# Other work between the links of dependent chains, and one query pass beside the layer norms

## The diff under test

It reorders events in four places. The first projections' chain gets the next block's key projections and weight products between its links. In node 0 the query passes of blocks 0 and 1 move between the key and value blocks, and that of block 2 ahead of slot 0; in slot 0 the keys of node 1 come first. The bridge gets node 2's first key pass between its links, and the key passes of node 2 go one slot earlier. In node 5 the query pass of block 3 moves from slot 20 into slots 21 and 22, beside the layer norms; the norms' rounded copies for L >= 4 go to the part of Wr that the last query-edge weight held, since NB and qE stay in use. The output weight of node 5 has one key for all four blocks, so it is loaded once.

```diff
@@ -121,17 +121,15 @@
 
 def first_node():
 
+
     out = []
     for b in range(4):
         out += [(("e0", b, m), 8) for m in range(CH)] + [(("qst", 0, b), 0)]
-    for b in range(4):
-        out += heads_pass("kh", 0, b, []) + [(("stk", 0, b), 0)]
-        out += [(("cvt", 0), 0)] if b == 1 else []
-    for b in range(4):
-        out += [(("vh", 0, b, t, ns), 8) for t in range(4) for ns in range(2)] + [(("stv", 0, b), 0)]
-        out += [(("cvt", 1), 0)] if b == 0 else [(("cvt", 2), 0)] if b == 2 else []
-    q0, q1 = heads_pass("qh", 0, 0, []), heads_pass("qh", 0, 1, [])
-    return out + q0 + [(("km", 0), 1), (("cvt", 3), 0)] + q1[:1] + weave(neg_chain(4, 1), q1[1:])
+    kh = [heads_pass("kh", 0, b, []) + [(("stk", 0, b), 0)] for b in range(4)]
+    vh = [[(("vh", 0, b, t, ns), 8) for t in range(4) for ns in range(2)] + [(("stv", 0, b), 0)] for b in range(4)]
+    qh = [heads_pass("qh", 0, b, []) for b in range(3)]
+    out += kh[0] + kh[1] + [(("cvt", 0), 0)] + qh[0] + kh[2] + kh[3] + vh[0] + [(("cvt", 1), 0), (("km", 0), 1)] + qh[1] + vh[1]
+    return out + weave(neg_chain(4, 2), vh[2]) + [(("cvt", 2), 0)] + vh[3] + [(("cvt", 3), 0)] + qh[2]
 
 
 def finish(s):
@@ -146,30 +144,38 @@
 
     s = 4 * c + qb
     pc, pq = divmod(s - 1, 4)
-    late = neg_chain(4 + 4 * c + 2, 2) if qb == 1 and c else []
+    late = neg_chain(4 + 4 * c + 2, 1 if c == 5 else 2) if qb == 1 else []
     if c == 5:
         tot, rec, hl, bc = finish(s - 1)
-        out = tot + GAP + rec + GAP + hl + GAP + weave(bc, GAP * 4)
+        gap = [(("gap",), 3)] if pc == 4 else GAP
+        out = tot + gap + rec + gap + hl + gap + weave(bc, gap * 4)
         wo = [(("wo", pc, pq, m), 8) for m in range(CH)]
         out += wo[:1] + weave(late, wo[1:])
         if pc == 4:
             out += GAP + [(("qe", 5, pq, m), 8) for m in range(CH)] + [(("qst", 5, pq), 0)] + GAP
-            out += heads_pass("qh", 5, pq, GAP)
+        elif pq == 2:
+            out += last_norms(2)
         else:
-            out += last_norms(pq)
+            heads = [(("qh", 5, 3, m), 8) for m in range(4 * pq, 4 * pq + 4)]
+            norms = last_norms(pq)
+            if pq == 0:
+                out += weave(norms, heads)
+            else:
+                cut = norms.index((("st1", 7), 8))
+                out += weave(norms[:cut], heads) + [(("qn", 5, 3, 1), 2)] + norms[cut:cut + 2] + weave(neg_chain(27, 1), norms[cut + 2:cut + 14]) + norms[cut + 14:]
         return out
     n = c + 1
-    kh = heads_pass("kh", n, qb, [])
+    kq = qb + 1 if n == 2 else qb
+    kh = heads_pass("kh", n, kq, []) if kq < 4 else []
     kn1 = kh[-1:]
     kh = kh[:-1]
     vh = [(("vh", n, qb, t, ns), 8) for t in range(4) for ns in range(2)] if n >= 2 else []
-    stk, stv = [(("stk", n, qb), 0)], [(("stv", n, qb), 0)] if n >= 2 else []
+    stk, stv = [(("stk", n, kq), 0)] if kq < 4 else [], [(("stv", n, qb), 0)] if n >= 2 else []
     cvt = []
     if qb and 3 * c + qb + 3 < len(CONVERTED):
         cvt = [(("cvt", 3 * c + qb + 3), 0)]
     if s == 0:
-        q2, q3 = heads_pass("qh", 0, 2, []), heads_pass("qh", 0, 3, [])
-        return q2[:2] + weave(neg_chain(5, 1), q2[2:]) + q3 + kh[:2] + weave(neg_chain(6, 2), kh[2:]) + kn1 + stk
+        return kh + kn1 + stk + heads_pass("qh", 0, 3, [])
     if s == 4:
         return kh + vh[:1] + kn1 + stk + vh[1:] + stv
     tot, rec, hl, bc = finish(s - 1)
@@ -177,6 +183,8 @@
     wo = [(("wo", pc, pq, m), 8) for m in range(CH)] + ([(("nst", pc, pq), 0)] if pc <= 2 else [])
     q = pc + 1
     qe = [(("qe", q, pq, m), 8) for m in range(CH)] + [(("qst", q, pq), 0)]
+    if kq == 4:
+        kh, vh, stk, stv = vh, [], stv, []
     out = (tot + kh[:1] + rec + kh[1:2] + hl + kh[2:3] + bc[:1] + kh[3:4] + bc[1:2] + kh[4:6] + bc[2:3] + kh[6:7] + bc[3:5] + kh[7:8]
            + bc[5:7] + kh[8:] + bc[7:])
     if n >= 2:
@@ -184,7 +192,7 @@
         out += vh[5:] + stv + qe + heads_pass("qh", q, pq, [])
     else:
         vq = [(("vh", 1, pq, t, ns), 8) for t in range(4) for ns in range(2)] + [(("stv", 1, pq), 0)]
-        out += kn1 + stk + cvt + wo + qe + weave(ready, vq[:7]) + vq[7:] + heads_pass("qh", q, pq, [])
+        out += kn1 + stk + cvt + wo + qe + weave(ready + late, vq[:7]) + vq[7:] + heads_pass("qh", q, pq, [])
     return out
 
 
@@ -192,7 +200,9 @@
 
     tot, rec, hl, bc = finish(3)
     vq = [(("vh", 1, 3, t, ns), 8) for t in range(4) for ns in range(2)] + [(("stv", 1, 3), 0)]
-    return (tot + rec + hl + bc + [(("wo", 0, 3, m), 8) for m in range(CH)] + [(("nst", 0, 3), 0)]
+    kh = heads_pass("kh", 2, 0, [])
+    return (tot + kh[:1] + rec + kh[1:2] + hl + kh[2:3] + weave(bc, kh[3:]) + [(("stk", 2, 0), 0)]
+            + [(("wo", 0, 3, m), 8) for m in range(CH)] + [(("nst", 0, 3), 0)]
             + [(("qe", 1, 3, m), 8) for m in range(CH)] + [(("qst", 1, 3), 0)] + vq + heads_pass("qh", 1, 3, []))
 
 
@@ -239,21 +249,23 @@
         out.append(e)
         if e[0] in ("kh", "qh") and e[3] == 4:
             out.append(("kn" if e[0] == "kh" else "qn", e[1], e[2], 0))
-        if held and e[0] in ("kh", "qh", "vh", "wo", "qe", "e0", "pr", "tot"):
+        if held and e[0] in ("kh", "qh", "vh", "wo", "qe", "e0", "pr", "tot", "st1"):
             out += held
             held = []
     return out + held
 
 
 def work_order():
-    seq = [e for e, _ in x_projections(0)]
+    first, second = x_projections(0), x_projections(1)
+    na, nb, nc, neg = first[-4:]
+    seq = [e for e, _ in first[:-4] + [na, nb] + second[:1] + [nc] + second[1:2] + [neg]]
     todo = list(range(9))
     for qb, count in enumerate((1, 2, 2, 2)):
         chain = (after_causal(qb - 1) if qb else []) + (x_projections(qb + 1) if qb < 3 else [])
         preps = [e for f in todo[:count] for e in prep(f)]
         todo = todo[count:]
         if qb == 0:
-            fill = chain + preps + [(("wol", g, ns), 4) for g in range(2) for ns in range(2)]
+            fill = (chain[2:5] + weave(chain[5:], preps[:8]) + preps[8:] + [(("wol", g, ns), 4) for g in range(2) for ns in range(2)])
         else:
             fill = chain[:16] + weave(preps, chain[16:]) if qb == 1 else weave(preps, chain)
         seq += interleave(causal_steps(qb), fill)
@@ -282,6 +294,8 @@
         return [("e0",)]
     if kind in ("qh", "kh", "vh") and e[1] == 0:
         return [(kind, 0)]
+    if kind == "wo" and e[1] == 5:
+        return [(kind, 5)]
     if kind in ("qh", "kh", "vh", "wo", "qe"):
         return [(kind, e[1], e[2])]
     return []
@@ -613,6 +627,13 @@
 
         def rstd_of(L):
             return moments[max(0, L // 2 - 1)][:, 512:1024]
+
+        def rounded(L):
+
+            if L < 4:
+                return NB3, qE3
+            at = plan.weight[("qe", 5, 3)][0] * 8192
+            return blk(Wr[:, at:at + 4096]), blk(Wr[:, at + 4096:at + 8192])
 
         def by_scalar(L):
 
...
@@ -979,12 +1000,10 @@
                         ve.wait_ge(S["v_ab"], no[("ab", (L - 5) // 2, m)])
                     if m == 0 and L:
                         ve.wait_ge(S["p_rg"], no[("st2", L - 1)])
-                    if m == 0 and L == 4:
-                        slot, count = plan.kept[("qst", 5, 3)]
-                        ve.wait_ge(S[f"d_qs{slot}"], 16 * count)
-                    ve.tensor_copy(out=NB3[:, m, :], in_=X[:, m, :]).then_inc(S["v_d1"], 1)
+                    D, Q = rounded(L)
+                    ve.tensor_copy(out=D[:, m, :], in_=X[:, m, :]).then_inc(S["v_d1"], 1)
                     ve.wait_ge(S["v_d1"], no[e])
-                    ve.tensor_tensor(out=qE3[:, m, :], in0=NB3[:, m, :], in1=NB3[:, m, :], op=OP.mult).then_inc(S["v_d2"], 1)
+                    ve.tensor_tensor(out=Q[:, m, :], in0=D[:, m, :], in1=D[:, m, :], op=OP.mult).then_inc(S["v_d2"], 1)
                 elif kind == "st1":
                     if e[1]:
                         ve.wait_ge(S["v_mu"], 8 * e[1])
...
@@ -1173,7 +1193,7 @@
                 elif kind == "sc":
                     i = e[1]
                     s, u = slot_of(i // 8)
-                    if i % 94 == 0:
+                    if i % 64 == 0:
                         ac.wait_ge(S["v_ev"], no[plan.neg_of[4 + s]])
                     if i < 9:
                         ac.wait_ge(S["p_cp"], no[("cp", 3, 1, 15)])
```

More of the change, by code:

```diff
@@ L744, in tensor_program @@
                 elif kind in ("st1", "st2"):
-                    D = NB3 if kind == "st1" else qE3
+                    D = rounded(e[1])[0 if kind == "st1" else 1]
                     if by_scalar(e[1]):
@@ L838, in tensor_program @@
                     c, qb, m = e[1:]
-                    W = weight(("wo", c, qb))
+                    W = weight(weights_of(e)[0])
                     if (c, qb) == (5, 3):
@@ L1158, in scalar_program @@
                         ac.wait_ge(S["p_rg"], no[("st2", L - 1)])
-                    ac.activation(out=NB3[:, m, :], in_=lnx[:, m, :], func=AF.Identity, bias=0.0, scale=1.0).then_inc(S["a_d1"], 1)
```

(4 more changed lines are left out.)

## What the kernel has to compute

```python
# layer 0: x is (8, 2048, 1024); 8 heads, 2 kv heads, latent 32, head 128
k = einsum('bkhl,ld->bkhd', (x @ wk_down), wk_up); v likewise
y = causal_softmax(q @ k^T * scale) @ v
x = layernorm(x + y @ wo)
# six nodes, each full (not causal) attention with 8 heads of 128
for c in range(6):
    nsrc = min(c + 1, 5); snode = c - nsrc
    q = ew[c, 0] * (nodes[c - 1] @ We[eq] + be[eq])
    k = ew[c, 1] * (nodes[snode] @ We[ek] + be[ek])
    v = ew[c, 2] * (nodes[snode + nsrc // 2] @ We[ev] + be[ev])
    nodes[c] = act_w[c] * mha(q, k, v, Wq[c], Wk[c], Wv[c], Wo[c]) + q
x = layernorm(x + layernorm(nodes[5]) * g + b)
```

## Where the time went without the edit

| what | value |
|---|---|
| time, median of 3 | 4103.82 us (4102.7 to 4108.03) |
| profiled execution | 4105.4 us, span of its slowest core 4104.4 us |
| spans of the 8 cores | 4085.4 to 4104.4 us |
| busy over the span | PE 3870.2 us (94%), DVE 1771.9 (43%), ACT 1924.0 (47%) |
| 600 to 700 us | PE 86.35 us busy, granted clock 0.95 |
| 700 to 800 us | PE 82.91 us busy, granted clock 0.91 |
| 3700 to 3800 us | PE 88.88 us busy, DVE 58.41, ACT 66.08 |
| 3800 to 3900 us | PE 88.50 us busy, DVE 58.99, ACT 65.13 |
| store of 1 MB into vh, median to landing | 16.5 us |
| store of 1 MB into kh, median to landing | 17.5 us |

### Its profile

One profiled execution on the slowest core, in us unless ns is written; L12 is line 12 of the kernel. 1 busy time (PEld: TensorE's weight loads), 2 busy tenths in 40 slices (PEclk: granted clock), 3 DMA queues, 4 the chain that ended last, 5 costly groups with the idle time before them and its releaser, 6 DMA issues.

```text
span 4104.4 us, 65525 instructions; the slowest of 8 cores (4085.4 to 4104.4 us)
## 1 busy us (share of the span) xinstructions
PE 3870.2 (94%) x20850; PEld 1605.6 (39%) x20850; DVE 1771.9 (43%) x3110; ACT 1924.0 (47%) x2019; POOL 39.4 (1%) x78
## 2 busy tenths in 40 slices
PE   5998988899999999999999999999999999999895
PEld 2333343334443334444444444444444444433331
DVE  3554544443443433444344334433443444335566
ACT  1345200254454265555555555554554555566664
POOL 0000000000000000000000000000000000000000
PEclk8999999999999999999999999999999999999997
DMA  9876785638656457765666674566555645544331
GB/s 172 176 168 160 150 216 123 134 124 236 182 167 206 157 181 225 211 178 193 215 193 197 204 235 147 208 206 202 165 213 195 196 152 187 183 155 147 134 130 65
DMA packets 174571, 727.10 MB, mean 177 GB/s; under 512 B 14832, under 2 KB 64240, under 8 KB 138736
## 3 DMA queue, kind: packets, MB, share of 16 engines
q1 hardware_dynamic: 83184, 402.38, 27.8%
q0 software_dynamic: 9568, 122.31, 16.4%
q10 hardware_dynamic: 81504, 198.22, 15.7%
HBM read 685.78 MB, written 163.58 MB: 207 GB/s over the span
## 4 chain that ended last, share of the span: by engine, by line
PE 87%; DMA 6%; DVE 4%; issue 3%; ACT 1%; DVEq 0%; ACTq 0%; SPq 0%; POOL 0%; POOLq 0%
PE psR L659 49%; PE psS L801 16%; PE psC L817 15%; PE psM L827 4%; DMA vh<-ST 2%; DMA KV<-kh 1%; PE psS L720 1%; PE psR L667 1%; DMA fus<-ST 1%; DMA Wr<-attn_wqT 1%; DMA kh<-ST 1%; PE psC L734 1%; DMA Wr<-ffn_Wk 1%; DVE NB L985 1%; DVE SRC L1005 0%
## 5 line engine op out<-in xcount | busy, mean ns | idle before, releaser
L1183 ACT ACTIVATE Pb<-psS,negC 128x1024 bf16<-128x1024 f32 x1536 | 1667.2, 1113 | 1558.7 <-PE psS L801 1262.5
L801 PE MATMUL psS<-QH,KV 128*128 128x512 bf16 x3072 | 918.4, 381 | 20.3 <-ACT Pb L1183 13.9
L817 PE MATMUL psC<-Pb,KV 128*128 128x512 bf16 x3072 | 916.1, 380 | 21.8 <-DVE ctxf L1066 11.4
L817 PEld LDWEIGHTS psC<-Pb,KV 128*128 128x128 bf16 x3072 | 297.9, 98 | 391.6 <-issue 41.4
L801 PEld LDWEIGHTS psS<-QH,KV 128*128 128x128 bf16 x3072 | 271.0, 98 | 422.7 <-issue 158.9
L659 PE MATMUL psR<-ctxn,Wr 128*128 128x512 bf16 x1664 | 397.9, 385 | 12.3 <-DVE ST L870 7.7
L659 PE MATMUL psR<-SRC,Wr 128*128 128x512 bf16 x1536 | 359.6, 380 | 8.1 <-DMA SRC<-x1b 7.7
L659 PE MATMUL psR<-NB,Wr 128*128 128x512 bf16 x1408 | 331.8, 380 | 5.0 <-DVE QH L870 2.0
L659 PE MATMUL psR<-qE,Wr 128*128 128x512 bf16 x1408 | 329.8, 379 | 4.0 <-DVE qE L1118 2.1
L1056 DVE CAST ST<-psR 128x512 bf16<-128x512 f32 x192 | 132.7, 691 | 412.7 <-PE psR L659 403.6
L870 DVE TENSOR_SCALAR QH<-psR,small_sb 128x512 bf16<-128x512 f32 x192 | 144.1, 751 | 334.3 <-PE psR L659 334.1
(11 more groups left out here) (156 smaller groups left out, 2507.5 us busy)
## 6 DMA issues: line engine op xcount, KB each, us to landing
Wr<-cvt SPq DMA_DIRECT2D x68, 2048.0 KB, 9.2
KV<-kh ACTq DMA_DIRECT2D x190, 512.0 KB, 4.6
KV<-vh ACTq DMA_DIRECT2D x376, 256.0 KB, 4.5
Wr<-fus SPq DMA_DIRECT2D x36, 2048.0 KB, 9.5
kh<-ST SPq DMA_DIRECT2D x24, 1024.0 KB, 17.5
vh<-ST SPq DMA_DIRECT2D x24, 1024.0 KB, 16.5
qR<-qsp SPq DMA_DIRECT2D x24, 1024.0 KB, 13.7
qsp<-qE SPq DMA_DIRECT2D x21, 1024.0 KB, 12.1
```

What stands on the lines that cost most here:

```text
L801: mm = te.matmul(out=psS[:, (i % 2) * 1024 + h * 512:(i % 2) * 1024 + h * 512 + 512], lhsT=Kr[U % 2][:, kt * 128:(kt + 1) * 128], rhs=qh4[ ...
L817: mm = te.matmul(out=psC, lhsT=Vr[U % 2][:, kt, :], rhs=Pf[:, i % 9, h * 512:(h + 1) * 512], start=(kt == 0), stop=(kt == 15))
L1183: ac.activation(out=Pf[:, i % 9, :], in_=psS[:, (i % 2) * 1024:(i % 2) * 1024 + 1024], func=AF.Exp, bias=negC[:, 4 + s, u:u + 1], scale=1. ...
```

## On the chip

About level: a run takes 0.4% more time than it did.

The kernel became slower: the ratio to the kernel before is 1.004 with a 95% interval of 1.0023 to 1.0056, 4120.74 and 4121.88 us against 4102.66 to 4108.03. The profiled execution took 4121.88 us.

The account below looks back on a forecast made before the run. TensorE was taken to bound the kernel, so its waits count: 18 - 12 + 8 + 8 + 6 + 7 = 35 us, lowered to 30 us for other cores, giving 4074 us, 8 times in 10 between 4052 and 4092.

Parts of the forecast that it names:

- The two stage waits of node 0: Node 0: query passes before the first two blocks remove 14.4 us of stage-buffer waits, plus about 4 us of slower clock.
- The value load: Before node 0's first probability-value product: one query pass instead of two covers the values' reload; 12 us lost, slow clock included.
- The source wait of node 1: Node 1's second key block: with keys first in slot 0 its 7.7 us wait goes, 8 us with the clock.
- The bridge: Key pass between the bridge chain's links fills half of rb's 7.6 us and 4.3 us for sums and ctxn: 8 us.
- The opening: Opening chain: projections between links that stopped TensorE 10.7 us in all save 6 us, some lost again to loads.
- Node 5: Last query pass (14 us) leaves slot 20 for waits in slots 21 and 22; VectorE busy, so half counts: 7 us.
- The strongest other side: Value load wants 43 us, conversions delay it, VectorE's queue cancels node 5's gain: 40 against 33 us, about 4112; slower 0.04.

## Afterwards

### Why the prediction was wrong

The forecast was 30 us faster, 4074 us; the kernel took 4121 us, 17 us slower than before. The main cause is the move of node 2's key passes: with them alone put back the kernel took 4109.3 to 4109.9 us. The second is node 5's query pass: put back alone, 4115.4 us. With both put back it took 4094 to 4107 us, against 4100 to 4109 us of the kernel before beside it. So only the opening and node 0, with slots 0 to 3, gain, and they gain 3 to 6 us where 20 us had been forecast for them (18 - 12 + 8 + 6), mostly because TensorE stood about 20 us longer for the values, not 12, and the opening gained nothing.

In the mean over the cores the change cost 15.8 us (4109.8 for 4094.0) where its terms had promised 35. Node 2 accounts for 22 us of the difference (8 forecast, 14 lost), the opening and node 0 for 17 (20 forecast, 3.4 gained), node 5 for 12 to 13 (7 forecast, 5.6 lost). Below, each term in turn.

- **The two stage waits of node 0 (14.4 us and 4 us of slow clock): right.** A query pass between the key and value blocks lets the stores land. The longest such wait is 0.7 us now, and TensorE was at full clock through that stretch.
- **The value load (12 us charged): right in kind, too small.** From the last value group to the first product the kernel before took 43.2 us (731.45 to 774.66), the new one 46.0 us (745.72 to 791.69). Of these, 35.0 us were covered by work before and 17.6 us now. The loss is 17.4 + 2.8 = 20.2 us. I had the 43 us and the missing pass, and still charged less than the pass itself. That the interval is so long is the conversion's doing: with the conversion moved away the weight load and the store beside it landed in 17.1 and 18.9 us instead of 39.2 and 41.2, and the wait fell from 24 to 28 us to 5 to 7 us. With that conversion issued in the middle of slot 0's query pass, the stretch up to the end of slot 3 was 18.7 us shorter than in the kernel before, so most of the 20 us forecast for it was there to be had; the conversion beside the last value store is the part that the forecast priced too low. In the mean over the cores the value wait grew from 6.5 to 25.2 us.
- **The source wait of node 1 (8 us): right, with a part given back.** The 7.7 us are gone; a weight wait of 2 to 4 us is new in slot 1.
- **The bridge (8 us gained): wrong, one of the two steps that failed most.** One of node 2's key passes, some 14 us, went between the links of the bridge, the stage between node 0's and node 1's attention, and 8 us of it were to fill waits. The bridge with slot 4 grew by 17.0 us, so none was filled. I read the waits between the links as room for TensorE and did not count what the filling costs VectorE, on which the same links run. The waits of the bridge after, core 7, 1322 to 1372 us:

```profile
PE psR L680 <- DVE ST L1062: 3.3, 5, 0.8
PE psR L680 <- DVE ctxn L1115: 2.7, 1, 2.7
PE psR L680 <- DVE NB L1128: 1.6, 2, 1.1
PE psR L680 <- DVE sums L1091: 1.5, 1, 1.5
PE psR L680 <- DVE rb L1101: 1.2, 1, 1.2
PE psR L680 <- DVE ctxf L1109: 1.1, 2, 0.9
PE psR L680 <- DVE sums L1094: 1.0, 1, 1.0
PE psR L680 <- DVE psR L902: 0.9, 1, 0.9
```

They sum to 13.3 us. The kernel before had 12.9 us in the same window (core 5):

```profile
PE psR L659 <- DVE ctxf L1090: 3.9, 6, 0.7
PE psR L659 <- DVE rb L1082: 3.6, 1, 3.6
PE psR L659 <- DVE ctxn L1096: 2.6, 1, 2.6
PE psR L659 <- DVE sums L1072: 1.7, 1, 1.7
PE psR L659 <- DVE NB L1109: 1.1, 1, 1.1
```

The old waits for rb and ctxf shrank by 5.2 us, and waits for the evictions of the keys took their place. The timeline shows the beat (start, length, what, idle before):

```profile
1345.35 1.89 PE L680 MATMUL psR<-SRC,Wr 128*128 128x512 bf16 x8 [0.75 <-DVE ST L1062]
1347.17 0.39 PE L680 MATMUL psR<-rb,small_sb 40*128 40x512 bf16 x1
1348.30 1.89 PE L680 MATMUL psR<-SRC,Wr 128*128 128x512 bf16 x8 [0.75 <-DVE ST L1062]
```

One key group and one product with rb are 2.28 us of TensorE work and come every 2.95 us: VectorE sets the pace, with 2.47 us of work for each pair (0.81 for the eviction, 0.43 for the square, 0.74 and 0.49 for the two operations on ctxf) and the gaps between operations that wait for each other.

The clock took its share, and differently by core. On cores 1, 2, 5 and 7 the bridge with slot 4 took 190.9 to 192.6 us, no more than the pass itself would add, with a granted clock of 0.91 to 1.00 and 0.83 to 0.91 in the first two stretches of 20 us. On cores 0, 3, 4 and 6 it took 197.0 to 200.3 us: there the granted clock was 0.83 and 0.76 in the same stretches, while key groups ran (timeline, core 4):

```profile
1324.08 3.57 PE L680 MATMUL psR<-SRC,Wr 128*128 128x512 bf16 x8 [0.53 <-DVE ST L1062]
```

The same eight matmuls take 1.89 us at full clock. The kernel before took 176.9 to 180.0 us, with 0.57 to 0.64 in the first stretch and 0.93 to 1.00 in the second.

- **Slot 7 (no term at all): the other step that failed most.** I took a pass moved from slot 7 into the bridge as neutral. Slot 7, the last of node 1's attention, gave back 3.3 us of about 14 in the mean. A pass less between its loads and stores brought a weight load, a source load, the value store and a conversion within 3 us (1826.3 to 1829.3 us on core 7). One key load of the attention then took 21.6 us (18.6 to 24.2 on the eight cores), where the next was issued 15 us after it and the slowest seen before took 11.5 us on this core and 13.4 on another. TensorE stood 3.4 to 8.9 us, 5.4 in the mean, and ran at half clock for 3 to 10 us. With the passes put back the wait was gone and the slot took 139.5 us again. With the conversion moved 61 us later in the slot the late load moved with it (25.1 us, TensorE stopped 8 us); issued 23 us behind the first group of transfers it was still in flight at the next one, and six of eight cores stood 3.5 to 9.5 us.
- **The opening (6 us): wrong.** The norm chain's waits fell from 10.7 to 5.4 us, but the next two weights were not there sooner: their waits rose from 4.1 and 3.4 us to 7.0 and 6.7 us. The DMA was busy for 0.98 of the first 100 us before and 0.99 after. Node 0 started at 533.6 us before and 533.3 us after (means).
- **Node 5 (7 us gained): wrong in sign.** The last query pass left slot 20 for slots 21 and 22, where the waits for the layer norms' operands were to take up half of it. Slot 20 became 12.4 us shorter, and slots 21 to 23 together 18.0 us longer. The pass brought eight evictions and eight squares to VectorE, on which the norms run too, and the wait for the norms' operands in slot 21 was 9.2 us with the pass and 6.8 with the pass alone put back. That VectorE's longer queue is the reason fits these waits; no run took the evictions away from VectorE. I had named this and still counted half the pass as gain.
- **The strongest other side** was named with two causes, the value load and VectorE's queue in node 5, at 4112 us, but "slower" was given 4 in 100. Both causes came true in kind; slot 7, the bridge and the opening were missing in it. Its 40 us against 33 us do not follow from the forecast's own terms, whose gains without node 5 are 40 us.

What stays open: with both later parts put back the slowest core gained 24 us (medians 4121.3 and 4097.1, with the kernel before at 4103.3 and 4104.3 beside them), though alone they gave 12 and 5 to 6. In the mean over the cores, 17.2 us of the profiled difference lie behind slot 3, where the moved passes are, and 5.7 us before it, where the two kernels have the same order of work; with node 2's passes alone put back that first stretch took 1308.3 us, as in the changed kernel (1308.0). No run shows what makes it differ. No run joined the better place of the conversion beside the value store with both later parts put back either. An estimate from the stages: 1292.7 us to the end of slot 3 and 2784.6 us behind it make 4077 us in the mean over the cores, 17 us less than before.

### What to carry to other kernels

Time in which TensorE waits between the links of a VectorE chain is free only for work that adds nothing to VectorE's queue; a projection whose every group has to be evicted and squared there just changes the name of the wait. And a pass taken out of a stage that is limited by TensorE shortens it only if the transfers that were spread over it still have room: look at the latest load of the attention and at the time between two loads before calling a move neutral. When work is moved from behind a store to in front of it, charge the whole of its length as lost cover.

### What the runs showed of the hardware

A weight conversion issued by GpSimd (DRAM to DRAM, float32 to bf16), beside loads and stores of other queues, made them last twice as long: 39.2 and 41.2 us with it, 17.1 and 18.9 us without, and its own landing took 27 to 31 us in slot 0 of the changed kernel. A small load on a third queue suffers too: 512 KB on ScalarE's queue took 4.6 us in the median of the changed kernel's 190 such loads, and 19 to 24 us in slot 7 when a conversion and a 2 MB weight load were in flight. The queues are thus no protection of one against the other. The Trainium skill (DMA: Bandwidth & Descriptors, section "Queues, rings and completion order") says that each DMA engine goes round its queue rows packet by packet; the small load's slowing by others' traffic agrees with that.

After the value stop of 28.4 us TensorE's clock was at the lower of its two levels (1.2 GHz): the first projection group behind it, eight matmuls of 128x512, took 3.59 us, where eight at the full level take 1.89 us, as these lines of the changed kernel show (timeline of TensorE, core 7):

```profile
791.69 1.01 PE L838 MATMUL psC<-Pb,KV 128*128 128x512 bf16 x2 [28.44 <-DMA KV<-vh]
...
794.20 3.59 PE L680 MATMUL psR<-SRC,Wr 128*128 128x512 bf16 x8
```
